# Row maxima of attention scores by whole bank pairs, and the mixed-group copy ahead of the head's first exponential

**Profile.** How to read it: one execution, slowest core, us unless ns; L and a number is a source line. 1 busy time by engine, 2 the same in 40 slices (tenths; PEclk the granted TensorE clock), 3 DMA queues, 4 the chain that set the end, 5 groups by cost and what they waited for, 6 DMA issues and landing times. The chain is left out here.

```text
span 3834.3 us, 75491 instructions
## 1 busy us (share of the span) xinstructions
PE 3590.3 (94%) x20391; PEld 1645.9 (43%) x20391; DVE 3217.0 (84%) x6288; ACT 2561.6 (67%) x5372; POOL 485.7 (13%) x1054
## 2 busy tenths in 40 slices
PE   4999999999999994999999999699999999999996
PEld 2333333333333332666666666233333333333332
DVE  4888888898889857888888887688888898889884
ACT  2677777777777753555555555377777777777773
POOL 0010101110101011221221211010101111101001
PEclk6899999999999987999999999599999999999996
DMA  4333333333333323111111111333333333333341
GB/s 100 65 70 72 69 73 69 76 74 70 72 69 72 69 50 91 40 44 44 44 44 44 43 41 35 73 70 73 69 72 69 73 72 75 68 73 68 73 83 31
DMA packets 209108, 247.50 MB, mean 65 GB/s; under 512 B 33610, under 2 KB 116062, under 8 KB 208990
## 3 DMA queue, kind: packets, MB, share of 16 engines
q1 hardware_dynamic: 208990, 246.07, 31.7%
HBM read 49.98 MB, written 8.27 MB: 15 GB/s over the span
## 5 line engine op out<-in xcount | busy, mean ns | idle before, releaser
L633 ACT ACTIVATE ffn_probs<-ffn_shifted 128x512 f32<-128x512 f32 x3072 | 1694.8, 601 | 604.2 <-PE ffn_shifted L562 601.9
L717 DVE TENSOR_REDUCE ffn_neg_max<-ffn_score 128x2 f32<-128x1024 f32 (+1 forms) x1920 | 1856.2, 998 | 207.9 <-PE ffn_score L546 199.3
L562 PE MATMUL ffn_shifted<-ffn_queries,ffn_keys 50*128 50x512 f32 x3072 | 1239.0, 467 | 11.0 <-DMA ffn_queries<-ffn_neg_rows 6.0
L546 PE MATMUL ffn_score<-ffn_keys,ffn_queries 48*128 48x512 f32 x3072 | 1140.0, 451 | 6.5 <-DVE ffn_neg_max L717 6.2
L546 PEld LDWEIGHTS ffn_score<-ffn_keys,ffn_queries 48*128 48x128 f32 x3072 | 463.2, 188 | 1000.6 <-issue 638.0
L576 PE MATMUL ffn_mix<-ffn_probs,ffn_values 128*32 128x512 f32 x6144 | 827.5, 611 | 0.0
L562 PEld LDWEIGHTS ffn_shifted<-ffn_queries,ffn_keys 50*128 50x128 f32 x3072 | 505.8, 187 | 113.0 <-ACT ffn_probs L633 58.4
L1350 ACT ACTIVATE a_probs<-a_score,a_neg_max 128x128 f32<-128x128 f32 (+3 forms) x512 | 264.2, 525 | 219.1 <-DVE a_neg_max L1453 219.1
L848 POOL TENSOR_TENSOR ffn_neg_parts<-ffn_neg_max,ffn_zero 128x8 fp32r<-128x8 f32 x384 | 76.2, 198 | 2355.3 <-DVE ffn_neg_max L717 2355.3
L1231 PE MATMUL a_score<-a_k_rot,a_q_rot 128*128 128x128 f32 (+3 forms) x1024 | 345.9, 453 | 7.9 <-DVE a_k_rot L1446 7.2
L754 DVE STREAM_TRANSPOSE ffn_neg_rows<-ffn_neg_parts 32x32 f32<-32x32 f32 x1536 | 304.7, 198 | 19.8 <-POOL ffn_neg_parts L850 1.2
(11 more groups left out here) (140 smaller groups left out, 3531.1 us busy)
## 6 DMA issues: line engine op xcount, KB each, us to landing
ffn_queries<-ffn_q_parts SPq DMA_DIRECT2D x576, 128.0 KB, 3.8
ffn_keys<-ffn_k_parts SPq DMA_DIRECT2D x576, 128.0 KB, 3.8
a_q_swap<-a_q_raw SPq DMA_DIRECT2D x256, 64.0 KB, 2.0
a_k_swap<-a_k_raw SPq DMA_DIRECT2D x256, 64.0 KB, 2.0
ffn_w_qk<-folded_weights SPq DMA_DIRECT2D x96, 129.0 KB, 2.1
ffn_w_node<-folded_weights SPq DMA_DIRECT2D x96, 128.5 KB, 3.5
ffn_w_v<-folded_weights SPq DMA_DIRECT2D x96, 64.0 KB, 3.0
ffn_queries<-ffn_neg_rows SPq DMA_DIRECT2D x384, 8.0 KB
```

Source lines behind the costliest of these rows:

```text
L546: mm = pe.matmul(score_bank[i], q[rows, j % 4, i * P:(i + 1) * P].bitcast(F32R), k[rows, j % 4, :].bitcast(F32R), start=True, stop=True)
L562: pe.matmul(shifted_bank[i % 2][:, :], k[rows, h % 4, i * P:(i + 1) * P].bitcast(F32R), q[rows, h % 4, :].bitcast(F32R), start=True, stop= ...
L633: act.activation(probs[g][:, h % 4, i, :], shifted_bank[i % 2][:, :], ACT.Exp).then_inc(exp_done, 1)
L717: dve.tensor_reduce(neg_max[u % 2][:, col + n:col + n + width], score_pair[p][:, n * S:(n + width) * S].rearrange("p (c k) -> p c k", c=wi ...
```

**Old kernel.**

- time, median of 3 runs: 3838.09 us (3824.78 to 3841.93)
- profiled execution, its time: 3836.13 us
- profiled execution, its span: 3834.3 us
- PE busy: 3590.3 us, 94%
- DVE busy: 3217.0 us, 84%
- ACT busy: 2561.6 us, 67%
- POOL busy: 485.7 us, 13%

**Reference program.**

```python
x = x + 0.5 * ffn(layernorm(x))          # first FFN layer
x = x + attention(layernorm(x))          # causal, rotary, 16 heads
x = x + 0.5 * ffn(layernorm(x))          # second FFN layer, same weights

def ffn(inputs):                         # B, S, D = 8, 512, 128; 8 heads of 16
    nodes = {-1: inputs}
    for c in range(6):                   # six cells, each from earlier nodes
        q = ew[c, 0] * (nodes[in_q] @ We[eq] + be[eq])
        k = ew[c, 1] * (nodes[in_k] @ We[ek] + be[ek])
        v = ew[c, 2] * (nodes[in_v] @ We[ev] + be[ev])
        o = mha(q, k, v, Wq[c], Wk[c], Wv[c], Wo[c])     # full softmax over 512 keys
        nodes[c] = act_w[c] * o + q
    return layernorm(nodes[5], g, b)
```

**Change tried.** The last maximum of each odd head, so far two instructions over one bank each, becomes one instruction over both banks, as all other maxima are. The event counts follow: 16 maxima for a step and not 20. On ACT the copy of a mixed group, so far behind the first exponential of heads 0 and 4, stands in front of it.

```diff
-        MAX_EVENTS = 20
+        MAX_EVENTS = 2 * H
         def max_events(j, pair):
-            if j < 0:
-                return max_events(j + H, pair) - MAX_EVENTS
-            return 2 * j + j // 2 + (1, 3 if j % 2 else 2)[pair]
+            return 2 * j + pair + 1
...
-                if i % 2 or (j % 2 and i == 2):
+                if i % 2:
                     mm.then_inc(scores_ready, 1)
...
             def body(step, t, between=None):
                 for j in range(8):
+                    mixed_out(step, t, j)
                     for i in range(CH):
                         exp(step, t, j, i)
-                        if i == 0:
-                            mixed_out(step, t, j)
                         if i == 1:
                             work(step, t, j)
...
-                parts = 2 if j % 2 and p else 1
-                for n in range(parts):
-                    dve.wait_ge(scores_ready, step.count(MAX_EVENTS, max_events(j, p) - (parts - 1 - n)))
-                    width = 2 // parts
-                    dve.tensor_reduce(neg_max[u % 2][:, col + n:col + n + width],
-                                      score_pair[p][:, n * S:(n + width) * S].rearrange("p (c k) -> p c k", c=width),
-                                      AX.X, ALU.max, negate=True).then_inc(max_done, 1)
+                dve.wait_ge(scores_ready, step.count(MAX_EVENTS, max_events(j, p)))
+                dve.tensor_reduce(neg_max[u % 2][:, col:col + 2], score_pair[p][:, :].rearrange("p (c k) -> p c k", c=2),
+                                  AX.X, ALU.max, negate=True).then_inc(max_done, 1)
```

**Forecast.** PE was taken to bound the FFN layers, with short waits on DVE and ACT adding to its time. Copy (0.2 and 0.1 us) and maxima (0.1) gave 0.4 us in each of 96 steps, 38 us: 3802 us, range 3768 to 3846.

**After the run.** The kernel now needs 0.81% less time.

| | before | after |
|---|---|---|
| time, median | 3839.28 us (3824.78 to 3841.93, 4 runs) | 3804.61 us (3800.30 to 3810.52, 4 runs) |
| ratio | | 0.9919, 95% interval 0.9894 to 0.9944 |
| span of the profiled execution | 3834.3 us | 3798.5 us |

The kernel is 0.8% faster by the medians. Part of that seems to go with the clock that TensorE was granted: 30 later executions of the kernel before took from 3842.4 us (mean granted clock 0.956) down to 3818.8 us (0.962). Nine of them at 0.962 or 0.963 have a median of 3822.6 us; the three of the kernel after at 0.962 have one of 3802.0 us, 20.6 us or 0.5% less.

What follows compares the result with a forecast made beforehand.

Steps and rivals of the forecast that it cites:

- Head 0 gains 0.2 us from the copy: FFN steps, head 0: the copy fills ACT's idle time, the second exponential comes about 0.25 us earlier, PE saves 0.2 us.
- Head 4 gains 0.1 us: FFN steps, head 4: same shape as head 0 but not looked at; the copy saves 0.1 us of PE time.
- A merged pair saves 0.17 us of DVE time: Maxima on DVE: one bank costs 0.67 us, a pair 1.17, so merging saves 0.17 us, 0.67 in a step.
- The maxima give PE 0.1 us in a step: FFN steps: merged maxima save 0.1 us of PE time in a step; the rest only lengthens DVE's idle time.
- The rival, that a merged maximum ends 0.5 us later where DVE waits for scores: On PE's path once a step, with the copy's gain absorbed, it gives about 3885 us; chance of slower 0.15.

**Why the prediction was right.**

The forecast was 3802 us, in a sum of 38 us saved; the measured time is 3804.6 us, 34.7 us less than before, ratio 0.9919. The mechanism was right: in front, the copy fills time in which ACT was idle, and PE waits less. That the total came so close is in part luck. The sum put 0.4 us on a step, and the steps give 0.25 us, 24 us in all; 5.1 us of that go again in the attention layer, whose code is the same. Executions of the two kernels at the same mean granted clock (0.962 to 0.963) lie 20.6 us apart. What the medians have beyond that seems to go with the clock, which the forecast did not have: the kernel before was traced at 0.958, and other executions of it at that clock took 3834.5 to 3838.7 us.

The main cause is the copy of the mixed group. Standing behind the first exponential it delayed the second, and PE's in-order queue stood at the last shifted score until that was done; in front it fills time in which ACT was idle. In 1000 us of the first FFN, PE's weight loads of shifted scores waited 14.3 us for exponentials before and 3.4 us after. With the copy in front alone the kernel took 3809.8 us, ratio 0.9948 to the kernel before, against 0.9919 for both parts; with the merged maxima alone 3823.6 us, ratio 0.9978. About two thirds of the gain belong to the copy and one third to the maxima. Most of the copy's gain comes by head 4: a step took 27.15 us with the merged maxima alone, 27.10 with the copy in front in head 0 besides, and 26.99 with that of head 4 too.

Point by point:

- *Head 0 gains 0.2 us from the copy.* Right in mechanism: measured 0.25 us (3.66 to 3.41). But the step that took this as time of the kernel failed. Three heads later PE's projection needs weights whose load does not come sooner when PE does: its queue waits for DVE's transposes (495.8 us of 1000) and issued the load 7.95 us into a step before and 7.90 after, while PE began head 2's mix at 9.87 and 9.61. Head 3 grew from 3.65 to 3.82 us. With the copy alone in front it took 3.86, leaving out one step of 8.33, so most of what head 0 gained was lost there. With the load issued ahead of the query transfers, head 3 took 3.38 us in both kernels, and the change shortened a step by 0.42 us and not by 0.25. The wait at this projection stood in the trace of the kernel before (6.5 us in 1000), and the forecast did not look at what PE would run into.
- *Head 4 gains 0.1 us.* The size was right, in two terms that the forecast did not have: head 4 gained 0.28 us and head 5 lost 0.17. ACT must wait for the node projection before it goes on, so its remaining exponentials run over. With head 4's copy put back, head 4 returned to 3.66 and head 5 to 3.41 us.
- *A merged pair saves 0.17 us of DVE time.* Mis-sized: it saves 0.06 us (23.3 us for 384 instructions). The sum took recorded durations, 2 x 0.67 less 1.17. Successive maxima overlap in the records: two single ones and a pair, recorded without idle time between them, lasted 2.41 us together and not 2.51, and two pairs in the same place last 2.35. The Trainium skill, "VectorE: DVE Perf Modes", in the section on the TRN2 errata, gives 120 cycles at 0.96 GHz as the fixed term of an instruction that reads PSUM, from which an estimate would be 0.125 us for each one saved; the runs show 0.06, and the measurement decides.
- *The maxima give PE 0.1 us in a step.* Right: 0.09 with them alone, 0.05 of it in head 7, where PE's projection waits for DVE, and 0.04 in head 3.
- *The rival, that a merged maximum ends 0.5 us later where DVE waits for scores.* No head became longer with the maxima alone, so it did not reach PE.
- *Not in the forecast.* Of the 35.8 us between the two traces, 4.7 lie where the first FFN empties and 9.6 behind the last score, where the granted clock was 0.63 before and 0.75 after. A second trace of the kernel before had 0.67 there; the kernel before with only the weight load moved had 0.75. So this part does not belong to the changed instructions. It seems to come and go between executions of one kernel, whose times fall as the mean granted clock rises (3842.4 us at 0.956, 3818.8 at 0.962 in the kernel before); what decides it is not shown.

In the two traces, time at the ends thus about replaced what head 3 took back and what the attention layer cost; the forecast had none of the three.

**What to carry to other kernels.**

When a change lets an engine come sooner, follow it to the next thing that does not come sooner with it, above all a DMA whose issue hangs on another engine's queue; here a load issued one head earlier was worth another 1% on top of the change. Size a saved instruction by the distance between starts in a back-to-back run, not by recorded durations. Compare steady steps and the ends of a program separately, by a table of the lengths of the pipeline's units. For a change under 1%, compare executions at the same granted clock: here the spread of one kernel, 3818.8 to 3842.4 us, was as large as the gain.

**What the runs showed of the hardware.**

The load of the node weights, 128.5 KB, landed 3.5 us (median) after its issue behind three query transfers and 2.1 us ahead of them. The view of its tile, in the kernel after and in the one with the early load:

```profile
DMA to landing us min/median/max: 2.0/3.5/4.9
```

```profile
DMA to landing us min/median/max: 2.0/2.1/4.9
```

The attention layer took 873.6 to 875.7 us from first to last score in the four traces of kernels with split maxima and 878.4 to 880.5 in the four with merged ones, though its code is the same in all. The queues on the page, before and after:

```profile
q14 instruction: 62, 0.51, 0.1%
```

```profile
q14 instruction: 91, 0.75, 0.1%
```

All four traces with merged maxima have 91 packets in this queue, all four others 62. The Trainium skill, "Runtime: NRT & Kernel Launch", section "Instruction fetch mechanics", says that each engine fetches its instructions in blocks through a DMA queue of its own, and that a branch out of the fetched window waits for a fetch. The traces fit that. The time is lost at the six turns from one pass of the attention loop to the next, 1.0 to 1.3 us at each, of which a part is made up behind it. There DVE stood idle for 2.3 to 2.6 us before the maxima of the next scores in all four traces with merged maxima, and for 0.4 us in the four others; the first turn, before and after:

```profile
1633.19 0.69 DVE L1453 TENSOR_REDUCE a_neg_max<-a_score 128x1 f32<-128x512 f32 x1 [0.43 <-PE a_score L1233]
```

```profile
1617.82 1.69 DVE L1446 TENSOR_REDUCE a_neg_max<-a_score 128x1 f32<-128x128 f32 x4 [2.30 <-PE a_score L1226]
```

In the kernel after the first of these scores was done at 1614.62 us and DVE was free from 1615.52. At each of the six turns two packets of the instruction queue, 8 KB each, started within 0.7 us of the beginning of this idle time, in all four traces with merged maxima; in the others the queue moved none there. That DVE was waiting for its instructions is the reading that fits; no record names the engine that a packet is for.
